# A fused delta-rule attention and feed-forward kernel: sums and q/k products ahead of the transposes, and solve pieces, weight splits and exponentials in other slots

**Profile.** One profiled execution on the slowest core, in us unless ns is written; L12 is line 12 of the kernel. 1 busy time (PEld: TensorE's weight loads), 2 busy tenths in 40 slices (PEclk: granted clock), 3 DMA queues, 4 the chain that ended last, 5 costly groups with the idle time before them and its releaser, 6 DMA issues.

```text
span 2640.4 us, 71436 instructions
## 1 busy us (share of the span) xinstructions
PE 2445.7 (93%) x29120; PEld 2053.8 (78%) x29120; DVE 2005.8 (76%) x3293; ACT 1409.9 (53%) x2759; POOL 1882.6 (71%) x1831
## 2 busy tenths in 40 slices
PE   5584999999999999999999999999999889899998
PEld 4464788888888888888888888888887768788887
DVE  3676888888888888888888888888887768642221
ACT  2763565656565656565656565656564535432232
POOL 2287979797979797979797979797979881432322
PEclk9787999999999999999999999999999999999999
DMA  3322020202020202020202020202020202000000
GB/s 111 78 86 64 14 71 14 71 14 71 14 71 14 71 14 71 14 71 14 71 14 71 14 71 14 71 14 71 11 71 8 62 19 73 1 9 16 8 16 16
DMA packets 244636, 110.11 MB, mean 42 GB/s; under 512 B 220080, under 2 KB 233136, under 8 KB 239792
## 3 DMA queue, kind: packets, MB, share of 16 engines
q1 hardware_dynamic: 176608, 88.31, 12.5%
q10 hardware_dynamic: 67584, 17.05, 2.8%
q0 software_dynamic: 144, 0.52, 0.1%
HBM read 65.74 MB, written 40.11 MB: 40 GB/s over the span
## 4 chain that ended last, share of the span: by engine, by line
PE 45%; POOL 29%; issue 13%; DVE 7%; ACT 3%; DMA 1%; SPq 0%; POOLq 0%; ACTq 0%; DVEq 0%
POOL solve L232 10%; POOL step_tmp L230 9%; PE psB L679 8%; PE psS L679 7%; PE psA L679 7%; PE psW L801 7%; PE psO L791 5%; POOL rstd L574 3%; POOL mixbuf L658 3%; PE psT L772 2%; DVE conv L1265 2%; DVE acc L1296 2%; PE psR L782 2%; DVE conv_half L1265 2%; PE psR L720 2%
## 5 line engine op out<-in xcount | busy, mean ns | idle before, releaser
L1265 DVE SCALAR_TENSOR_TENSOR conv<-psA,taps_v,conv 128x496 f32<-128x496 f32 (+2 forms) x768 | 548.5, 714 | 19.2 <-ACT conv L1053 1.2
L232 POOL TENSOR_TENSOR solve<-solve,step_tmp 128x62 f32<-128x62 f32 (+17 forms) x496 | 460.7, 929 | 38.9
L1265 DVE SCALAR_TENSOR_TENSOR conv_half<-psS,taps_qk,conv_half 128x496 f32<-128x496 f32 (+2 forms) x648 | 463.2, 715 | 15.2
L574 POOL TENSOR_TENSOR rstd<-ms,half 128x4 f32<-128x4 f32 x256 | 260.0, 1016 | 286.0 <-ACT ms L1088 285.9
L1296 DVE SCALAR_TENSOR_TENSOR acc<-psW,rstd,acc 128x256 f32<-128x256 f32 x1024 | 423.0, 474 | 37.6 <-POOL rstd L574 35.4
L230 POOL TENSOR_TENSOR step_tmp<-solve 128x62 f32<-128x62 f32 (+17 forms) x496 | 430.0, 867 | 29.4
L801 PE MATMUL psW<-wo_hi,y_halves 128*128 128x256 f32 x2048 | 399.3, 293 | 21.8 <-DVE acc L1296 21.5
L1067 ACT ACTIVATE qkT<-conv_half 128x512 f32<-128x512 f32 x216 | 136.7, 633 | 517.8 <-DVE conv_half L1265 517.0
L1302 DVE TENSOR_TENSOR y_halves<-qkT,y_halves 128x512 fp32r<-128x512 f32 x256 | 232.6, 909 | 206.7 <-ACT y_halves L1082 206.7
L801 PEld LDWEIGHTS psW<-wo_hi,y_halves 128*128 128x128 f32 x2048 | 315.0, 190 | 26.9 <-DVE acc L1296 26.8
L791 PE MATMUL psO<-mixbuf,vtok 128*128 128x128 f32 x2048 | 297.3, 288 | 36.9 <-DMA mixbuf<-mix_d 33.7
(11 more groups left out here) (258 smaller groups left out, 5634.3 us busy)
## 6 DMA issues: line engine op xcount, KB each, us to landing
prods_d<-rows ACTq DMA_DIRECT2D x128, 130.0 KB, 2.9
solve<-prods_d SPq DMA_DIRECT2D x16, 1040.0 KB, 7.2
mix_d<-solve SPq DMA_DIRECT2D x16, 1024.0 KB, 4.8
mixbuf<-mix_d SPq DMA_DIRECT2D x128, 112.0 KB, 3.6
wvz_in<-in_w_vz SPq DMA_DIRECT2D x16, 516.0 KB, 4.2
wqk_in<-in_w_qk SPq DMA_DIRECT2D x16, 260.0 KB, 2.7
solve<-in_x SPq DMA_DIRECT2D x8, 512.0 KB, 4.4
wo_in<-in_w_o SPq DMA_DIRECT2D x16, 256.0 KB, 5.4
```

Source lines behind the costliest of these rows:

```text
L232: lambda: eng.tensor_tensor(rows_, rows_, tmp, ALU.subtract))
L574: pool.tensor_tensor(rstd[:, par, :], ms[:, par, :], half[:, 0:QC], ALU.pow).then_inc(rstd_ready, 1)
L1265: return dve.scalar_tensor_tensor(d, s, w[:, TAPS - 1 - j:TAPS - j], d, ALU.mult, ALU.add)
```

**Starting point.**

| what | value |
|---|---|
| median of the runs | 2642.81 us |
| the profiled execution's own time | 2642.2 us |
| its span | 2640.4 us |
| PE, DVE, ACT, POOL busy | 93%, 76%, 53%, 71% |
| chain that ended last, by engine | PE 45%, POOL 29%, issue 13%, DVE 7%, ACT 3% |
| mean granted TensorE clock | 0.979 |
| L1265 DVE conv and conv_half | 548.5 and 463.2 us |
| L232 and L230 POOL solve steps | 460.7 and 430.0 us |
| L574 POOL rstd | 260.0 us, 256 of them |

**Task.**

```python
q = _l2norm(q)
kk = _l2norm(kk)
beta = jax.nn.sigmoid(b_raw)
g = -jnp.exp(A_log) * jax.nn.softplus(a_raw + dt_bias)
decay = jnp.exp(g)
...
def step(state, inp):
    q_t, k_t, v_t, b_t, d_t = inp
    state = state * d_t[..., None, None]
    Sk = jnp.einsum('bhi,bhij->bhj', k_t, state)
    delta = (v_t - Sk) * b_t[..., None]
    state = state + jnp.einsum('bhi,bhj->bhij', k_t, delta)
    o = jnp.einsum('bhi,bhij->bhj', q_t, state)
    return (state, o)
...
y = o * jax.nn.silu(zz)
y = y * jax.lax.rsqrt(jnp.mean(y * y, axis=-1, keepdims=True) + 1e-06) * norm_w
out = jnp.einsum('btv,ov->bto', y.reshape(B, T, VDIM), W_out)
```

**Modification.** In TensorE's slot the products of q and k and the sums of squares stand ahead of the transposes of v and the projection of z. On ScalarE the mean square and the stores of the products stand ahead of v and gate accordingly. The exponentials stay at the end of slot 1 and are followed by one small Silu; the second half of the wo weights moves from slot 1 to slot 2. The high parts of the q/k weights are made in slots 6 and 7 instead of 7 and 8, apart from their taps, and the next load of these weights waits for the taps too. GpSimd's budget for a slot and the sizes of its pieces are given in nanoseconds, and weight splits count against it. On VectorE add_out stands ahead of y_rest in slot 2, and wo_rest_half behind conv_v.

```diff
@@ SyncE
             def load_qk(n):
                 sp.wait_ge(wqk_ready, 2 * n)
+                if n > 3:
+                    sp.wait_ge(taps_set, 2 * (n - 3))
                 sp.dma_start(wqk_in[:, :], w_qk[n]).then_inc(ld_wqk, 16)
@@ GpSimd
-            SLOT_ROOM, POW_ROOM = 2800, 1100
+            SLOT_NS, SPLIT_NS, POW_NS = 6200, 750, 3000
...
-                size = (2 * TH * T, 2 * TH * TH)
-                return ([(norms, 100)]
...
-                        + [(lambda r=r: step(r), 2 * NV * r * (T - r) + 80) for r in range(T - 1, 0, -1)]
...
+                ns = (2200, 1250)
+                return ([(norms, 750)]
...
+                        + [(lambda r=r: step(r), 500 + 7 * r * (T - r) // 1) for r in range(T - 1, 0, -1)]
...
+                    room = SLOT_NS
                     if n_qk == NCH:
-                        if j in (7, 8):
-                            qk_rest_half(i + 3, j - 7)
+                        if j in (6, 7):
+                            qk_rest_half(i + 3, j - 6)
+                            room -= SPLIT_NS
                     if not last:
                         for a in {13: (0,), 14: (1, 2), 15: (3,)}.get(j, ()):
                             vz_rest_quarter(i + 1, a)
-                    room = SLOT_ROOM
+                            room -= SPLIT_NS
                     while parts and room >= parts[0][1] // 2:
@@ TensorE
-                    turn_v(s, v)
-                    if j < NV:
-                        pe.wait_ge(wvz_ready, i * 4 + (2, 4)[j])
-                    z_proj(s, v, c * CH)
                     done = half_of(i, j, n_qk, n_before)
                     if done and done[1] == 1:
                         pe.wait_ge(ms_ready, s - 1 if not first or j else 0)
...
                     if not (first and j == 0):
                         sums_of(s - 1)
+                    turn_v(s, v)
+                    if j < NV:
+                        pe.wait_ge(wvz_ready, i * 4 + (2, 4)[j])
+                    z_proj(s, v, c * CH)
@@ ScalarE
+            def taps_of_half(n, a):
+
+                act.wait_ge((q_conv, k_conv)[a], n * NCH)
+                act.activation(taps_qk[:, a, :], wqk_in[:, 4 * P + TAPS * a:4 * P + TAPS * (a + 1)], ACT.Copy).then_inc(
+                    taps_set, 1)
+
             def qk_high_half(n, a):
 
                 act.wait_ge(ld_wqk, (n + 1) * 16)
-                act.wait_ge((q_conv, k_conv)[a], n * NCH)
-                act.activation(taps_qk[:, a, :], wqk_in[:, 4 * P + TAPS * a:4 * P + TAPS * (a + 1)], ACT.Copy)
+                act.wait_ge((q_mm, k_mm)[a], n * NCH)
...
+                    if n_qk == NCH and j in (7, 8):
+                        taps_of_half(i + 3, j - 7)
...
-                    if n_qk == NCH and j in (7, 8):
-                        qk_high_half(i + 3, j - 7)
                     if c < n_qk:
                         tap_half(i * NCH + (EARLY + c), v)
-                    v_to_tokens(s)
-                    gate(s)
+                    if n_qk == NCH and j in (6, 7):
+                        qk_high_half(i + 3, j - 6)
+                    if j == 2 and not first:
+                        wo_high(i, 1)
                     if not (first and j == 0):
                         mean_square(s - 1, 1 - v)
                     if done and done[1] == 1:
                         rows_out(done[0], (EARLY - 1 + c) % 2, False)
+                    v_to_tokens(s)
+                    gate(s)
...
-                    if j < NV and not first:
-                        wo_high(i, j)
-                    if j == 1 and not last:
+                    if j == EXP_SLOT and not last:
                         decay_exp(i + 1)
+                        act.activation(small[0:1, 7:8], small[0:1, 5:6], ACT.Silu)
+                    if j == 0 and not first:
+                        wo_high(i, 0)
@@ VectorE
+                    if j == EXP_SLOT + 1:
+                        add_out(s - 2, v, (j - 2) % NU // 2 * QC)
                     if not (first and j == 0):
                         y_rest(s - 1, 1 - v)
-                    if not (first and j < 2):
+                    if j != EXP_SLOT + 1 and not (first and j < 2):
                         add_out(s - 2, v, (j - 2) % NU // 2 * QC)
+                    if not (last and j == NU - 1):
+                        conv_v(s + 1, 1 - v)
                     if j in (1, 2) and not first:
                         wo_rest_half(i, j - 1)
-                    if not (last and j == NU - 1):
-                        conv_v(s + 1, 1 - v)
```

More of the change, by code:

```diff
@@ L138, in build_program @@
             "o_mm", "y_ready", "y_sq", "out_mm", "ms_ready", "rstd_ready", "acc_done"))
-        sum_mm, ld_mix_end, wo_split = sem("sum_mm"), sem("ld_mix_end"), sem("wo_split")
+        sum_mm, ld_mix_end, wo_split, taps_set = map(sem, ("sum_mm", "ld_mix_end", "wo_split", "taps_set"))
         ld_ffn, had_mm, had_ev, had_add, w2_ready, w_high, w_low, lora_high, lora_low, msk = map(sem, (
@@ L192, in build_program @@
         STEPS = T - 1
+        EXP_SLOT = 1
         N_POW = 4
@@ L532, in if_first_store @@
                         pool.wait_ge(st_mix, kk_ * 16)
-                size = (2 * TH * T, 2 * TH * TH)
-                return ([(norms, 100)]
[L537 to L541, removed]
-                        + [(lambda r=r: step(r), 2 * NV * r * (T - r) + 80) for r in range(T - 1, 0, -1)]
-                        + [(lambda h=h: beta_out(h), size[h]) for h in range(2)])
+                ns = (2200, 1250)
+                return ([(norms, 750)]
+                        + [(lambda n=n: norm_powers(n), POW_NS) for n in range(N_POW)]
+                        + [(lambda h=h: scale_q(h), ns[h] * 3 // 5) for h in range(2)]
+                        + [(lambda f=f, h=h: f(h), ns[h]) for f in (decay_q, decay_k) for h in range(2)]
+                        + [(scales, 750)]
+                        + [(lambda h=h: beta_k(h), ns[h]) for h in range(2)]
+                        + [(lambda r=r: step(r), 500 + 7 * r * (T - r) // 1) for r in range(T - 1, 0, -1)]
+                        + [(lambda h=h: beta_out(h), ns[h]) for h in range(2)])
             def subtract_decays(kk):
@@ L593, in period @@
                     if not (isinstance(i, int) and i == NKH - 2):
-                        parts += [(lambda: subtract_decays(i + 2), 1536), (lambda: mask_decays(i + 2), 1000)]
+                        parts += [(lambda: subtract_decays(i + 2), 3000), (lambda: mask_decays(i + 2), 1900)]
                 else:
```

**Forecast.** The prediction took TensorE at 7.87 us a slot as the pace, with 5.5 us a period lost to late ScalarE, long y_rest and late GpSimd. Gains of 1.5, 1.5 and 0.5 us, 3.5 a period, 49 us in all, gave 2594 us (2565 to 2634).

**Effect.** Run time went up by 0.63%.

The changed kernel takes 2658.57 us, the median of 4 runs (2657.55 to 2661.48); the kernel before took 2642.80 us beside it. The ratio is 1.0063, with a 95% interval of 1.005 to 1.0076: slower by 0.6%.

What follows compares the result with a forecast made beforehand.

Steps and rivals of the forecast that it cites:

- the long y_rest: First four slots, VectorE: y_rest once a period takes 2.61 us instead of 0.69; 0.5 of 1.9 us counted as gain.
- a wrong bound: Long middle: TensorE busy all through the last seven slots, 7.87 us each; in the five before, GpSimd hands on results late.
- pieces in nanoseconds and an earlier rstd: Slots 4 to 8, GpSimd: with weight splits one slot earlier, these should give back about 1.5 us a period.
- The 2.2 us: Loss a period in slots 4 to 8, which take 41.59 us, 8.32 each, against 7.87 us a slot.
- add_out ahead of y_rest behind the exponentials: VectorE, slot behind the exponentials: add_out (1.65 us) fills the wait for ScalarE; 1.5 of the extra 1.7 us gained a period.
- save TensorE nothing: TensorE, sums ahead of the transposes: no saving from the sums themselves, as the same matmuls run in another order.
- TensorE standing 0.3 us a slot for the square of y: Strongest opposing case: sums have 0.45 us of slack; standing in some 220 slots gives about 2709 us; slower had chance 0.10.

**Why the prediction was wrong.**

**Main cause.** The change made the kernel slower because y_rest meets GpSimd's solve more often. y_rest is VectorE's subtraction that forms the low half of y, once in each of the sixteen slots of a period (the work for one key head); it has two inputs in SBUF, it stands in the loop that bounds every slot, and a solve step on GpSimd that it meets (one multiplication or subtraction of the triangular solve) holds it up. 117 of 256 y_rests started on a solve step after the change and 63 before, and all y_rests together grew from 232.6 to 264.7 us. With one input of y_rest taken from PSUM (its gate left out), none was held up (0.681 to 0.695 us in all 256 cases of each kernel), and the changed kernel took 2576.8 us, the kernel before 2598.2 us: taking the collisions away gave back 81.8 us after the change and 43.4 us before it. 38.4 us more of them, less 21.4 us that the change gains without them, are the 17 us by which it is slower there (2658.6 against 2641.6).

Of the parts of the change that were tried apart, the new packing of the solve's pieces into slots is the costly one. Put alone into the kernel before, it made it 34.5 us slower, with 128 y_rests on solve steps. With the old packing back in the changed kernel, the time fell by 27.2 us to 2631.4, 0.4% faster than the kernel before. But 113 y_rests still started on solve steps then, and of the 27.2 us only some 13 are y_rest's; some 12 are those of wo_lo (the low half of the output weights), another VectorE instruction with two inputs in SBUF. So the packing isn't the only part that brings y_rest onto the solve.

**Failed step: the long y_rest.** The prediction saw that y_rest once took 2.61 us instead of 0.69, said that this depends on where GpSimd stands at that moment, and counted 0.5 us of gain a period. The term has the wrong sign. The excess of y_rest (what all of a period take over 0.69 us each) was 3.44 us before, 1.93 of it in slot 3 and the rest spread over others, and rose to 6.05: 2.6 us lost instead of 0.5 us gained. Behind that lies a wrong bound. The prediction had TensorE pacing the last seven slots with 7.87 us and GpSimd's lateness slots 4 to 8. In fact a loop of VectorE and ScalarE takes 7.82 us, and nearly every slot takes that plus what y_rest is held up. With y_rest alone taken off GpSimd's path in the kernel before, slots 4 to 8 fell to 7.82 us with GpSimd's work as it was.

The Trainium skill, in "SBUF — State Buffer", section "Summary: rules for kernel authors", states that when VectorE has two SBUF inputs while a GpSimd instruction reads SBUF, the second to issue "**fully blocks**" until the first finishes. The traces agree for solve steps: one y_rest that started inside a step ended 0.55 us behind it. The Trainium skill, in the same page's section "Who interferes with whom", states that with at most one SBUF input, outside the 2-port modes, a VectorE instruction doesn't contend with GpSimd. The traces agree: y_rest with one input from PSUM took 0.681 to 0.695 us in all cases. They disagree with the rule for two inputs where GpSimd raises a few elements to a power: 45 y_rests of the kernel before started during the 1.01 us of rstd (GpSimd's power that turns a mean square into a factor), and none was longer than 0.70 us. Here the measurement decides; why it is so no run shows.

**Wrong too: pieces in nanoseconds and an earlier rstd as a gain of 1.5 us a period.** The 2.2 us that this was to be taken from weren't there. The window of slots 4 to 8 began inside the long slot 3; cut from y_rest to y_rest these slots took 39.70 us, 0.6 us more than five times 7.82. GpSimd's lateness was real, but small: in the long middle of the kernel before, TensorE stood some 0.8 us a period for the split q/k weights (11.5 us in 13 times), and VectorE 0.24 us a period for rstd. After the change both waits are gone from the middle, and GpSimd's share of the chain fell from 29% to 12%. But in the kernel before, y_rest often ran in the shelter of rstd (45 of 256), and after the change once. So what was meant as relief exposed it to the solve steps. The packing alone was a loss.

**Right only without the block of sums: add_out ahead of y_rest behind the exponentials, counted at 1.5 us.** With the sums and q/k products put back behind the transposes, slots 1 and 2 took 16.08 us instead of 18.20 in the kernel before, a gain of 2.1 us a period from all that was rearranged there; what moving add_out (the addition of the output) gave alone isn't shown. In the whole change they took 17.68 us, a gain of 0.5: with the sums in front, wo_lo met a GpSimd instruction (1.37 us instead of 0.48), and the exponentials started 0.5 us later than without them.

**The block of sums: "save TensorE nothing", and as a risk TensorE standing 0.3 us a slot for the square of y.** The block is the sums of squares and q/k products put ahead of the transposes. On the kernel before, the block alone left the time the same (1.0009, 0.9999 to 1.0019). On top of the rest of the change it cost 16.1 us (2642.4 to 2658.6), mostly in slots 1 and 2. TensorE's weight loads waited for the square 22 times in the whole execution of the changed kernel, 13.6 us, and never before 2037 us of the span, so in the long middle the feared standing did not come about; the way to a slower kernel that came true was not the one named.

What stays open: how much of the 27 to 34 us of the packing is due to each piece that moved. The moved weights, the small Silu and add_out were not tried each alone. The two edits of the packing also don't add up exactly with the others, since each shifts where y_rest falls on GpSimd.

**What to carry to other kernels.**

Take the length of one instruction seriously where it varies among equal ones: subtract its shortest time from its mean, and see if a slot is the constant plus that excess. If it is, that instruction is likely in the loop that sets the pace. Sort its durations by what the other engines ran when it started, to find what holds it, and test that with an edit that takes one input elsewhere, as here (81.8 us). Before GpSimd's work is packed otherwise beside VectorE, find VectorE's instructions with two SBUF inputs in the loop, and look for a way to give them one input from PSUM or a place where GpSimd runs something that doesn't hold them. Here the input from PSUM left out the gate, so it is a test and not yet a kernel to keep.

**What the runs showed of the hardware.**

A subtraction of 128x512 on VectorE took 0.681 to 0.694 us in all 256 cases of the changed kernel with one input from PSUM, 117 of them started during a solve step on GpSimd. With both inputs in SBUF it took up to 2.46 us in the changed kernel. A scalar_tensor_tensor on two SBUF inputs (wo_lo, 128x256) took 1.37 us where it started during a GpSimd multiplication (128x512), and 0.48 us where GpSimd stood idle. The convolutions, which read one input from PSUM, took 714 ns each before and after.

Unexpected was that rstd (128x4, 1.01 us) and the powers of inv_norm (128x16, some 2.9 us each) on GpSimd did not hold y_rest: 74 of 74 that started during one stayed at 0.69 us in the kernel before, though both instructions read SBUF.
